# Row shifts turned by TensorE instead of VectorE, and the token scatter moved out of the last head

## The chip, the cores and the metric

The kernel runs on one core of one Trainium2 chip. The time is the device time of one execution in microseconds; 2576.71 us is the median of three executions of the kernel before (2574.29, 2576.71, 2579.56). In the text PE is TensorE (PEld its weight loads), DVE is VectorE, ACT is ScalarE, POOL is GpSimd and SP is SyncE, whose queue issues most DMAs.

## The reference

Two sequences of 2048 tokens with 256 features pass through attention with relative positions, and a top-1 mixture of experts gates the result:

```python
xn = _layernorm(x, axis=-1)
# attention, 16 heads of 16 features, M = 128
content  = jnp.einsum('bhqd,bhkd->bhqk', q, k)
relative = jnp.einsum('bhqd,qkd->bhqk', q, rel_k[idx])      # idx = clip(k - q, -M, M) + M
w = jax.nn.softmax((content + relative) / jnp.sqrt(hd), axis=-1)
s = (w @ v + einsum('bhqk,qkd->bhqd', w, rel_v[idx])) @ Wo.T + bo
# experts: each token goes through the one of 8 experts that its logits pick
out = jnp.einsum('etd,te->td', gelu(xn @ W1) @ W2, one_hot)
x = x + s * silu(out)
```

## The kernel before

There are three stages, each a block that ends only when all engines have finished it. `project` makes the norm, the projections and the routing table (which slot each token takes). `attend` does the attention of 32 pairs of head and sequence; below, such a pair is called a head. `experts` first turns and projects the attention output (L1294, L1301), then runs 39 tiles of 128 tokens through their experts, fetching tokens by the table `slots`.

In `attend` each engine runs the same loop by its own instruction order: a head has 16 steps (one for each block of 128 rows), and the loop counts `off` through them. The object `Step(hb, off - lag)` says which head and row block a job works on at this `off`: the score pass (`ps`, L975) has lag 0, the second pass of transposed scores (`pst`, L984) has lag 18, and the weighting of the values (`pout`, L933) has lag 19. So one step of PE holds jobs for different heads. Its order is: for `u` = 0 to 3 a `ps` and a `pst` matmul of 512 columns; after `u` = 1 one `prel` matmul (L997) and the block of `pout` matmuls (`key_values`); at the end two or three transposes into `pband` (L1011) and two into `psmall` (L1017). `ps` and `pst` have two PSUM buffers each, so `ps` of `u` = 1 waits until DVE has finished the last piece of the step before.

DVE reduces each `ps` piece to row maxima (L1091, L1093) and, after piece 0, copies `psmall` into `pwin_T` (`window`, L1073). ACT takes the exponentials of `pst` (L1151), copies `pband` (L1132, which `pout` waits for), evacuates `prel` (L1140) and computes the band's exponentials (L1162). POOL masks one tile for each step (`left_T`, L847).

Once in four steps (`off % 4`) the row maxima of four blocks are ready. POOL then splits six shift values for each row into bf16 terms in `shb` (L857 to L870, at `off % 4 == 0`). Those have to stand as six extra rows of `q_back`, turned by 90 degrees, before `pst` of that head begins. Before, DVE turned them as 32x32 blocks into `shT` (L1063, at the last piece of `off % 4 == 1`; `shb` is padded to 32 columns for this), and POOL wrote them with four copies, one for each group of 32 partitions, each waiting for the last (L837, at `off % 4 == 2`). There are 4 such groups in each head, 128 in all.

The table that `experts` needs is written by 32 indirect DMAs of POOL, one for each tile of 128 tokens (L908), two in each step of the last head's tail; after the loop SP waits for them and loads the table into `slots` (L779), and the block ends when that has landed.

Of the kernel before, what the change touches and what calls it, by code (L numbers as in the profile page):

```python
# [12 lines left out]
P = 128  # L13
# [502 lines left out]
def attend(nc, io, dram, con, pos_i, slots, attn):  # L516
# [13 lines left out]
    with ExitStack() as ctx:  # L530
# [33 lines left out]

        shb = two("shb", [P, CH, 32], BF16)
        shT = sb("shT", [P, CH, 32], BF16)
# [16 lines left out]
        pnear = psmall[:, 0:NEARW]  # L583

# [22 lines left out]
        rows_link = sem("rows_link")  # L607
# [79 lines left out]
        CONSTS = 20  # L687

        with nc.Block() as block:

            @block.sync
            def _(sp):
                def step(hb, off):
# [28 lines left out]
                    if hb == 1 and off < TILES:  # L722
                        sp.dma_start(dram["x_s"][off * P:(off + 1) * P, 0, :], x_tok[off * P:(off + 1) * P, :]).then_inc(x_copied, 16)
                    if off % CH != 1:
                        return
# [52 lines left out]
                sp.wait_ge(slots_filled, 16 * TILES)  # L778
                sp.dma_start(slots[:, :, :], dram["slots"].rearrange("(t p) k -> p t k", p=P)).then_inc(slots_in, 16)  # L779
# [4 lines left out]
            def _(pool):  # L784
# [3 lines left out]
                for p in range(2):  # L788
                    pool.memset(rel_ends[p][:, :, :], 0.0).then_inc(const_set, 1)
                    pool.memset(shb[p][:, :, :], 0.0).then_inc(const_set, 1)  # L790
# [25 lines left out]
                def step(hb, off):  # L816

                    q = Step(hb, off - 6)
                    if off % CH == 2 and q.valid:
                        pool.wait_ge(rows_tp, q.count(4, q.r + 1))  # L820
                        if q.r == 0:
                            wait(pool, st_mm, q.count(64, -64))

                        left = Step(hb, off - LAG_T - 2)
                        if left.valid:
                            pool.wait_ge(left_ready, left.count(16, left.s + 1))
                        sides = Step(hb, off + LAG_R - 4)
                        pool.wait_ge(sides_done, sides.count(4, sides.r + 1) if sides.valid else NBH * 4)
                        if off % NB == 10:
                            pool.wait_ge(v_built, q.count(1, 1))  # L830
                        if hb == 0:
                            pool.wait_ge(slots_set, 16)
                        rows = q_back[q.par][ROWS:ALLROWS, q.r * CW:(q.r + 1) * CW].rearrange("p (g b c) -> p b g c", g=CH, b=P // 32)
                        for b in range(P // 32):
                            if b > 0:
                                pool.wait_ge(rows_link, q.count(12, 3 * q.r + b))
                            ins = nc.gpsimd.tensor_copy(rows[:, b], shT[32 * b:32 * b + SHIFTS, :, :])  # L837
                            ins.then_inc(rows_link if b < P // 32 - 1 else rows_copied, 1)
                        pool.wait_ge(rows_copied, q.count(4, q.r + 1))

# [9 lines left out]
                    if off % CH == 0 and y.valid:  # L850
# [3 lines left out]
                        t = shb[y.r % 2][:, :, 0:SHIFTS].rearrange("p g (k t) -> p g k t", k=2)  # L854
# [46 lines left out]

                    first = 2 * NB + 3
                    if at_end(hb) and first <= off < first + TILES // 2:
                        if off == first:
                            pool.wait_ge(slots_set, 16)
                        for k in range(2):
                            i = 2 * (off - first) + k
                            pool.indirect_dma_start(out=dram["slots"][:, :], out_offset=bass.IndirectOffsetOnAxis(ap=pos_i[:, i:i + 1], axis=0),  # L908
                                                    in_=tok_i[:, i, :], in_offset=None).then_inc(slots_filled, 16)
# [4 lines left out]
            def _(pe):  # L914
                def step(hb, off):
# [3 lines left out]
                    w = Step(hb, off - LAG_T - 1)  # L919
                    o = Step(hb, off - LAG_O)  # L920
                    ended = Step(hb, off - LAG_T - 2)

# [45 lines left out]
                    for u in range(CH):  # L968
# [21 lines left out]
                        if u == 1 and x.valid:  # L990
# [14 lines left out]
                    if t.valid:  # L1005
# [16 lines left out]
            def _(dve):  # L1022
# [10 lines left out]
                def step(hb, off):  # L1033
# [4 lines left out]
                    shifted = Step(hb, off - 5)  # L1038
# [37 lines left out]
                    for u in range(CH):  # L1076
# [20 lines left out]
                        if u == CH - 1 and off % CH == 1 and shifted.valid:  # L1097
                            shift_rows()
# [16 lines left out]
            def _(act):  # L1115
                def step(hb, off):
# [25 lines left out]
                    if w.valid:  # L1142
                        near_keys()
# [361 lines left out]
```

## Time and profile before

| | |
|---|---|
| median of three executions | 2576.71 us |
| the profiled execution's own time | 2579.56 us |
| its span | 2577.9 us |
| PE busy | 2396.3 us, 93% |
| PE weight loads | 1161.6 us, 45% |
| DVE busy | 1846.1 us, 72% |
| ACT busy | 1677.7 us, 65% |
| POOL busy | 1036.9 us, 40% |
| POOL copies `q_back<-shT` | 148.4 us in 512 |

The attention takes from 157 us to 2198 us of the span, in a steady rhythm; the experts take the rest. Matmuls overlap one another, and the profile models their ends: what a matmul costs is read from the distance between two starts, not from its duration. A bracket behind a row gives the idle time of that engine before the row, and what ended it.

### The profile page before, as it was taken

What the parts mean: (1) busy time and instruction counts of PE and PEld (TensorE: products, weight loads), DVE (VectorE), ACT (ScalarE), POOL (GpSimd) and SP (SyncE); (2) the same over time, 40 slices, a digit from 0 to 9 for tenths busy, and PEclk for the clock granted to TensorE, in tenths of its full rate; (3) what the DMA queues carried; (4) which work ended last, traced back from release to release, by engine and by line L of the source; (5) the groups of instructions that cost most, each with busy time, mean ns of one, the idle gap of its engine ahead of it and who ended that gap; (6) DMA issues with size and microseconds to landing.
All of it is one profiled execution on the core that took longest, in us unless ns stands there. A gap on an engine that the chain in (4) does not pass through costs nothing. (4 is left out here: it accounts for less than half of the span.)

```text
span 2577.9 us, 47614 instructions
## 1 busy us (share of the span) xinstructions
PE 2396.3 (93%) x14704; PEld 1161.6 (45%) x14704; DVE 1846.1 (72%) x5113; ACT 1677.7 (65%) x3898; POOL 1036.9 (40%) x2491
## 2 busy tenths in 40 slices
PE   5838999999999999999999999999999998699998
PEld 3511444444444444444444444444444443566666
DVE  6558888888888888888888888888888881333333
ACT  4523777777777777777777777777777776211211
POOL 1233444444444444444444444444444436133332
PEclk8965999999999999999999999999999999899999
DMA  5568888777777777777777777777777752832221
GB/s 163 169 153 265 254 273 268 228 232 243 240 242 227 242 240 246 240 240 240 245 245 235 236 241 242 237 227 242 238 248 229 238 181 51 301 102 67 67 66 51
DMA packets 351154, 540.98 MB, mean 210 GB/s; under 512 B 30608, under 2 KB 259392, under 8 KB 350912
## 3 DMA queue, kind: packets, MB, share of 16 engines
q1 hardware_dynamic: 336880, 502.76, 62.9%
q0 software_dynamic: 14032, 35.24, 4.7%
q8 instruction: 122, 2.00, 0.3%
q14 instruction: 120, 0.98, 0.1%
HBM read 272.60 MB, written 269.43 MB: 210 GB/s over the span
## 5 line engine op out<-in xcount | busy, mean ns | idle before, releaser
L1093 DVE TENSOR_REDUCE part<-ps 128x1 f32<-128x512 f32 (+3 forms) x2048 | 1185.5, 588 | 365.6 <-PE ps L975 358.1
L1151 ACT ACTIVATE probs_T<-pst 128x512 f32<-128x512 f32 (+3 forms) x2048 | 986.4, 526 | 406.1 <-PE pst L984 402.0
L975 PE MATMUL ps<-k_front,q_front 96*128 96x512 bf16 x2048 | 791.3, 393 | 12.1 <-DVE part L1091 1.9
L933 PE MATMUL pout<-probs_T,v_far 128*32 128x512 f32 (+3 forms) x4864 | 546.9, 534 | 52.7 <-ACT probs_T L1132 38.9
L847 POOL TENSOR_TENSOR left_T<-probs_T,left_mask 128x128 f32<-128x128 f32 x512 | 220.0, 430 | 731.1 <-ACT probs_T L1132 581.5
L975 PEld LDWEIGHTS ps<-k_front,q_front 96*128 96x128 bf16 x2048 | 198.8, 97 | 588.3 <-DVE part L1093 275.6
L984 PE MATMUL pst<-q_back,k_left 102*128 102x512 bf16 (+3 forms) x1024 | 350.5, 344 | 1.7 <-ACT probs_T L1151 1.5
L984 PE MATMUL pst<-q_back,k_right 102*128 102x512 bf16 (+3 forms) x1024 | 348.8, 342 | 2.8 <-issue 2.4
L1162 ACT ACTIVATE band<-band,negm 128x384 f32<-128x384 f32 (+1 forms) x512 | 305.5, 597 | 0.1
L933 PEld LDWEIGHTS pout<-probs_T,v_far 128*32 128x32 f32 x4864 | 171.8, 108 | 287.6 <-issue 261.5
L1091 DVE CUSTOM_DVE_ANT_0 band<-ps,band 128x256 f32<-128x256 f32 (+2 forms) x704 | 299.4, 425 | 0.0
L1140 ACT ACTIVATE rel<-prel 128x257 f32<-128x257 f32 x512 | 209.4, 409 | 85.8 <-PE prel L997 78.3
L1132 ACT ACTIVATE probs_T<-pband 128x384 f32<-128x384 f32 (+1 forms) x512 | 242.4, 474 | 8.2 <-PE pband L1011 8.2
L1011 PE MATMUL pband<-ident,band 128*128 128x128 f32 x1472 | 247.3, 274 | 0.0
L1073 DVE COPY pwin_T<-psmall 128x256 f32<-128x256 f32 x512 | 212.6, 415 | 47.9 <-PE psmall L1017 39.9
L880 POOL TENSOR_TENSOR rel<-rel,zero 128x1016 f32<-128x1016 f32 x128 | 240.8, 1882 | 0.0
L1011 PEld LDWEIGHTS pband<-ident,band 128*128 128x128 f32 x1472 | 185.0, 141 | 108.5 <-issue 26.7
L1017 PE MATMUL psmall<-ident,pwin 128*128 128x128 f32 x1024 | 195.5, 273 | 0.0
L997 PE MATMUL prel<-rel_k,q_front 96*128 96x257 bf16 x512 | 144.3, 282 | 40.3 <-DMA q_front<-q_terms 27.1
L837 POOL COPY q_back<-shT 6x128 bf16<-6x128 bf16 x512 | 148.4, 290 | 49.2 <-POOL rel L880 9.8
L1323 PE MATMUL ph<-w,xsT 128*128 x312 | 146.7, 593 | 1.2 <-DVE xsT L1419 1.2
L1340 PE MATMUL py<-w,hT 128*128 x624 | 141.2, 379 | 1.8 <-DVE hT L1425 1.8
(160 smaller groups left out, 2128.9 us busy)
## 6 DMA issues: line engine op xcount, KB each, us to landing
rel_scores<-rel SPq DMA_DIRECT2D x128, 1024.0 KB, 8.2
band_probs<-band SPq DMA_DIRECT2D x128, 768.0 KB, 3.9
pwin<-band_probs SPq DMA_DIRECT2D x128, 512.0 KB
band<-rel_scores SPq DMA_DIRECT2D x64, 768.0 KB, 6.6
band<-rel_scores SPq DMA_DIRECT2D x64, 576.0 KB, 5.2
w<-in_w_dram SPq DMA_DIRECT2D x16, 1024.0 KB, 14.4
band<-rel_scores SPq DMA_DIRECT2D x64, 128.0 KB, 5.9
q_terms<-terms SPq DMA_DIRECT2D x48, 128.0 KB
```

The lines of the kernel that those rows point to most:

```text
L847: nc.gpsimd.tensor_tensor(left_T[:, w.s, :], own, left_mask[:, :], ALU.mult).then_inc(left_ready, 1)
L880: nc.gpsimd.tensor_tensor(sides, ends.unsqueeze(3).to_broadcast([P, CH, 2, M - 1]), zero_sides, ALU.add).then_inc(sides_done, 1)
L933: return nc.tensor.matmul(pout[32 * g:32 * g + 32, c0:c1], values, probs, start=first, stop=False, skip_group_check=True)
L975: nc.tensor.matmul(ps1[u % 2][:, :], q_front[a.par][:, a.s * P:(a.s + 1) * P], k_front[a.par][:, u * CW:(u + 1) * CW], start=True, stop=Tr ...
L984: mm = nc.tensor.matmul(pst[u % 2][:, c0:c1], k[:, t.s * P:(t.s + 1) * P], q_back[t.par][:, u * CW + c0:u * CW + c1], start=True, stop=True)
L1011: mm = nc.tensor.transpose(pband[:, (i - t.s + 1) * P:(i - t.s + 2) * P], band[t.par][:, i, b * P:(b + 1) * P], con["ident"][:, :])
L1073: nc.vector.tensor_copy(pwin_T[:, :, w.s * P:(w.s + 1) * P], pnear.rearrange("p (b c) -> p b c", b=2)).then_inc(winT_evac, 1)
L1091: ins = nc.vector.tensor_tensor_reduce(dst, src, dst, 1.0, LOWEST, ALU.add, ALU.max, peak)
L1093: ins = nc.vector.tensor_reduce(peak, src, AX_X, ALU.max)
L1132: nc.scalar.activation(probs_T[w.s % 2][:, c0:c1], pband[:, c0 - b0:c1 - b0], ACT.Copy).then_inc(bandT_evac, 1)
L1151: ins = nc.scalar.activation(probs_T[t.s % 2][:, u * CW + c0:u * CW + c1], pst[u % 2][:, c0:c1], ACT.Exp, scale=SCALE)
L1162: nc.scalar.activation(band[y.par][:, y.s, c0:c1], band[y.par][:, y.s, c0:c1], ACT.Exp, bias=negm[y.par][:, y.s:y.s + 1], scale=SCALE).the ...
```

## The change

- The four-column-group turn moves from DVE to PE: four bf16 transposes of `shb` (now 6 columns wide) into a part of the PSUM bank of `psmall` that was free (`prow`), right behind `prel` at `u == 1` of the steps with `off % 4 == 2`.
- Since `prow` lies in the bank of `psmall`, PE first waits for DVE's copy of that bank (`winT_evac`) in the same step, for the shifts (`shift_ready`), and for the evacuation of the group before (`rows_copied`). At the end of the step the `psmall` transposes wait for `rows_copied` too.
- ACT copies the turned rows into `q_back` in one instruction, behind the evacuation of `prel`. POOL's four copies and DVE's turn are gone, with two memsets at the start.
- The 32 indirect DMAs of POOL go to the first 32 steps of `hb == 1` (the third and fourth head), one in each step, and SP loads `slots` at `hb == 2`, `off == 2`.

```diff
+        prow = psmall[0:SHIFTS, NEARW:512].bitcast(BF16)
...
+                    if hb == 2 and off == 2:
+                        sp.wait_ge(slots_filled, 16 * TILES)
+                        sp.dma_start(slots[:, :, :], dram["slots"].rearrange("(t p) k -> p t k", p=P)).then_inc(slots_in, 16)
...
                 loop(step)
-                sp.wait_ge(slots_filled, 16 * TILES)
-                sp.dma_start(slots[:, :, :], dram["slots"].rearrange("(t p) k -> p t k", p=P)).then_inc(slots_in, 16)
...
-                    q = Step(hb, off - 6)
-                    if off % CH == 2 and q.valid:
-                        pool.wait_ge(rows_tp, q.count(4, q.r + 1))
...
-                        for b in range(P // 32):
-                            if b > 0:
-                                pool.wait_ge(rows_link, q.count(12, 3 * q.r + b))
-                            ins = nc.gpsimd.tensor_copy(rows[:, b], shT[32 * b:32 * b + SHIFTS, :, :])
-                            ins.then_inc(rows_link if b < P // 32 - 1 else rows_copied, 1)
...
-                    if at_end(hb) and first <= off < first + TILES // 2:
...
+                    if hb == 1 and off < TILES:
+                        if off == 0:
                             pool.wait_ge(slots_set, 16)
...
+                        pool.indirect_dma_start(out=dram["slots"][:, :], out_offset=bass.IndirectOffsetOnAxis(ap=pos_i[:, off:off + 1], axis=0),
+                                                in_=tok_i[:, off, :], in_offset=None).then_inc(slots_filled, 16)
...
+                    def shift_rows():
+
+                        pe.wait_ge(shift_ready, y.count(4, y.r + 1))
+                        wait(pe, rows_copied, y.count(4, y.r))
+                        if w.valid:
+                            wait(pe, winT_evac, w.count(16, w.s + 1))
+                        for g in range(CH):
+                            mm = nc.tensor.transpose(prow[0:SHIFTS, g * P:(g + 1) * P], shb[y.r % 2][:, g, :], con["ident_bf"][:, :])
+                        mm.then_inc(rows_tp, 1)
...
+                        if u == 1 and off % CH == 2 and y.valid:
+                            shift_rows()
                         if u == (2 if w.s == 0 else 1) and w.valid:
                             key_values()
...
+                        if off % CH == 2 and y.valid:
+                            pe.wait_ge(rows_copied, y.count(4, y.r + 1))
...
-                    def shift_rows():
-                        dve.wait_ge(shift_ready, shifted.count(4, shifted.r + 1))
-                        wait(dve, rows_copied, shifted.count(4, shifted.r))
-                        nc.vector.transpose(shT[:, :, :].rearrange("p g k -> p (g k)"), shb[shifted.r % 2][:, :, :].rearrange("p g k -> p (g k)")).then_inc(rows_tp, 1)
...
+                    def shift_rows():
+
+                        act.wait_ge(rows_tp, shifted.count(4, shifted.r + 1))
+                        nc.scalar.activation(q_back[shifted.par][ROWS:ALLROWS, shifted.r * CW:(shifted.r + 1) * CW], prow, ACT.Copy).then_inc(rows_copied, 1)
```

PE before, in a step with `off % 16 == 6` of the steady part, from its first `ps` to the `ps` behind the `pout` block (the words in brackets are the semaphores that the instruction waits for):

```order
L975 MATMUL ps_0<-k_front,q_front 128x512 [waits s1_used]
L984 MATMUL pst<-q_back,k_right 128x384 [waits exp_done]
L975 MATMUL ps_1<-k_front,q_front 128x512 [waits s1_used]
L984 MATMUL pst<-q_back,k_left 128x256 [waits exp_done]
L997 MATMUL prel<-rel_k,q_front 128x257 [waits r_evac]
L933 MATMUL pout<-probs_T,v_far 32x512 [waits bandT_evac,exp_done]
L933 MATMUL pout<-probs_T,v_far 32x512 x3
L975 MATMUL ps_0<-k_front,q_front 128x512 [waits s1_used]
```

The same place in the changed kernel:

```order
L957 MATMUL ps_0<-k_front,q_front 128x512 [waits s1_used]
L966 MATMUL pst<-q_back,k_right 128x384 [waits exp_done]
L957 MATMUL ps_1<-k_front,q_front 128x512 [waits s1_used]
L966 MATMUL pst<-q_back,k_left 128x256 [waits exp_done]
L979 MATMUL prel<-rel_k,q_front 128x257 [waits r_evac]
L902 MATMUL psmall<-ident_bf,shb 6x128 [waits winT_evac,rows_copied,shift_ready]
L902 MATMUL psmall<-ident_bf,shb 6x128 x3
L915 MATMUL pout<-probs_T,v_far 32x512 [waits bandT_evac,exp_done]
L915 MATMUL pout<-probs_T,v_far 32x512 x3
L957 MATMUL ps_0<-k_front,q_front 128x512 [waits s1_used]
```

Four small matmuls and a wait for DVE, ACT and POOL now stand ahead of the `pout` block.

ACT in the changed kernel, in a step with `off % 4 == 2`: the copy of the turned rows stands between the evacuation of `prel` and the third exponential.

```order
L1135 ACTIVATE probs_T<-pst 128x512 [waits st_mm]
L1119 ACTIVATE rel<-prel 128x257 [waits ends_done,rel_out1,r_mm]
L1124 ACTIVATE q_back<-psmall 6x512 [waits rows_tp]
L1135 ACTIVATE probs_T<-pst 128x384 [waits st_mm]
```

POOL in the changed kernel, in the first steps of `hb == 1`: an indirect DMA now ends each step, and the `q_back` copies that stood ahead of a `left_T` are gone.

```order
L822 TENSOR_TENSOR left_T<-probs_T,left_mask 128x128 [waits bandT_evac]
L812 TENSOR_TENSOR rel_ends<-rel,zero 128x4x2 [waits r_evac]
L855 TENSOR_TENSOR rel<-rel,zero 128x4x2x127
L879 DMA slot_tokens<-tok_i,pos_i 4992x2
L822 TENSOR_TENSOR left_T<-probs_T,left_mask 128x128 [waits bandT_evac]
L879 DMA slot_tokens<-tok_i,pos_i 4992x2
```

## Rows read from the trace of the kernel before

**Rows 1.** Busy time by stretch; columns: PE, PEld, DVE, ACT, POOL, PE clock, DMA share

```profile
1000.00:1700.00 700.00, 680.29 (x4602) 303.96 (x4599) 573.59 (x1632) 547.76 (x1296) 304.36 (x805) 1.00 0.76 238
```

**Rows 2.** Timeline of PE, DVE, ACT, `off % 16 == 14`; columns: start, duration in us

```profile
1512.37 0.38 PE L975 MATMUL ps<-k_front,q_front 96*128 96x512 bf16 x1
...
1512.80 0.08 DVE L1091 DVE_READ_ACCUMULATOR2_ANT part<- 128x1 f32 x1
1512.80 0.31 DVE L1063 STREAM_TRANSPOSE shT<-shb 128x128 bf16<-128x128 bf16 x1
...
1512.94 0.39 PE L975 MATMUL ps<-k_front,q_front 96*128 96x512 bf16 x1
1513.03 0.65 DVE L1093 TENSOR_REDUCE part<-ps 128x1 f32<-128x512 f32 x1
...
1513.59 1.06 PE L933 MATMUL pout<-probs_T,v_far 128*32 128x512 f32 x8
1513.61 0.41 DVE L1073 COPY pwin_T<-psmall 128x256 f32<-128x256 f32 x1
...
1514.59 0.39 PE L975 MATMUL ps<-k_front,q_front 96*128 96x512 bf16 x1
...
1515.02 0.89 DVE L1093 TENSOR_REDUCE part<-ps 128x1 f32<-128x512 f32 x2 [0.40 <-PE ps L975]
1515.18 0.77 ACT L1151 ACTIVATE probs_T<-pst 128x384 f32<-128x384 f32 x2 [0.54 <-PE pst L984]
```

**Rows 3.** Timeline of PE and DVE, the step with `off % 16 == 2`

```profile
1527.53 1.06 PE L933 MATMUL pout<-probs_T,v_far 128*32 128x512 f32 x8
...
1527.60 0.42 DVE L1073 COPY pwin_T<-psmall 128x256 f32<-128x256 f32 x1
```

**Rows 4.** Timeline of PE, DVE and ACT, the step with `off % 16 == 6`

```profile
1543.88 0.38 PE L975 MATMUL ps<-k_front,q_front 96*128 96x512 bf16 x1
...
1544.31 0.68 DVE L1093 TENSOR_REDUCE part<-ps 128x1 f32<-128x512 f32 x1
...
1544.46 0.49 ACT L1132 ACTIVATE probs_T<-pband 128x384 f32<-128x384 f32 x1
...
1544.90 0.41 DVE L1073 COPY pwin_T<-psmall 128x256 f32<-128x256 f32 x1
...
1545.10 1.06 PE L933 MATMUL pout<-probs_T,v_far 128*32 128x512 f32 x8 [0.23 <-ACT probs_T L1132]
```

**Rows 5.** Timeline of PE and DVE, the step with `off % 16 == 10`

```profile
1499.14 0.41 DVE L1073 COPY pwin_T<-psmall 128x256 f32<-128x256 f32 x1
...
1499.29 1.06 PE L933 MATMUL pout<-probs_T,v_far 128*32 128x512 f32 x8
```

**Rows 6.** Timeline of PE, two places with a 128-column bf16 matmul

```profile
1504.11 0.22 PE L984 MATMUL pst<-q_back,k_left 102*128 102x128 bf16 x1
1504.17 0.38 PE L975 MATMUL ps<-k_front,q_front 96*128 96x512 bf16 x1
...
1532.31 0.22 PE L984 MATMUL pst<-q_back,k_left 102*128 102x128 bf16 x1
...
1532.46 0.64 PE L933 MATMUL pout<-left_T,rv_left 128*32 128x512 f32 x4
```

**Rows 7.** Groups of the page, section 5; columns: busy us, mean ns, idle before

```profile
L1011 PEld LDWEIGHTS pband<-ident,band 128*128 128x128 f32 x1472 | 185.0, 141 | 108.5 <-issue 26.7
```

**Rows 8.** Timeline from the end of the attention to the experts

```profile
2194.36 0.95 POOL L908 DMA_INDIRECT slot_tokens<-tok_i,pos_i  x1 [0.30 <-issue]
...
2197.68 0.42 DVE L1110 TENSOR_TENSOR attn<-prel,rden 128x256 f32<-128x256 f32 x1
2198.44 0.36 SPq L779 DMA_DIRECT2D slots<-slot_tokens  x1
2204.31 0.37 SPq L1243 DMA_DIRECT2D wo<-in_woT_dram  x1
```

**Rows 9.** DMA issues: size, median us from issue to landing

```profile
slots<-slot_tokens SPq DMA_DIRECT2D x1, 39.0 KB, 5.4
```

More of the change, by code:

```diff
@@ L563, in attend @@
         sh = sb("sh", [P, CH, 2], F32)
-        shb = two("shb", [P, CH, 32], BF16)
-        shT = sb("shT", [P, CH, 32], BF16)
+        shb = two("shb", [P, CH, SHIFTS], BF16)
         rden = sb("rden", [P, NB], F32)
@@ L606, in attend @@
         rows_tp = sem("rows_tp")
-        rows_link = sem("rows_link")
         rows_copied = sem("rows_copied")
@@ L685, in near_columns @@
             return bl[0] * P, (bl[-1] + 1) * P
-        CONSTS = 20
+        CONSTS = 18
         with nc.Block() as block:
@@ L789, in _ @@
                     pool.memset(rel_ends[p][:, :, :], 0.0).then_inc(const_set, 1)
-                    pool.memset(shb[p][:, :, :], 0.0).then_inc(const_set, 1)
                     pool.memset(rel[p][:, :, 0:1], 0.0).then_inc(const_set, 1)
@@ L816, in step @@
                 def step(hb, off):
-                    q = Step(hb, off - 6)
-                    if off % CH == 2 and q.valid:
-                        pool.wait_ge(rows_tp, q.count(4, q.r + 1))
[L821 to L833, printed above, removed]
-                        for b in range(P // 32):
-                            if b > 0:
-                                pool.wait_ge(rows_link, q.count(12, 3 * q.r + b))
-                            ins = nc.gpsimd.tensor_copy(rows[:, b], shT[32 * b:32 * b + SHIFTS, :, :])
-                            ins.then_inc(rows_link if b < P // 32 - 1 else rows_copied, 1)
-                        pool.wait_ge(rows_copied, q.count(4, q.r + 1))
                     w = Step(hb, off - LAG_T - 1)
@@ L853, in step @@
                         four = slice(4 * y.r, 4 * y.r + 4)
-                        t = shb[y.r % 2][:, :, 0:SHIFTS].rearrange("p g (k t) -> p g k t", k=2)
+                        t = shb[y.r % 2][:, :, :].rearrange("p g (k t) -> p g k t", k=2)
                         pool.wait_ge(rmax_ready, g + 1)
@@ L900, in step @@
                         pool.dma_start(dram["slots"].rearrange("(t p) k -> p t k", p=P), empty[:, :, :]).then_inc(slots_set, 16)
-                    first = 2 * NB + 3
-                    if at_end(hb) and first <= off < first + TILES // 2:
-                        if off == first:
+                    if hb == 1 and off < TILES:
+                        if off == 0:
                             pool.wait_ge(slots_set, 16)
[L906 to L909, printed above, removed]
+                        pool.indirect_dma_start(out=dram["slots"][:, :], out_offset=bass.IndirectOffsetOnAxis(ap=pos_i[:, off:off + 1], axis=0),
+                                                in_=tok_i[:, off, :], in_offset=None).then_inc(slots_filled, 16)
                 loop(step)
@@ L919, in step @@
                     w = Step(hb, off - LAG_T - 1)
+                    y = Step(hb, off - 6)
                     o = Step(hb, off - LAG_O)
                     ended = Step(hb, off - LAG_T - 2)
+                    def shift_rows():
[6 more added lines that the diff above has]
+                        mm.then_inc(rows_tp, 1)
                     def turn_back():
@@ L1037, in step @@
                     last = Step(hb, off - 1)
-                    shifted = Step(hb, off - 5)
                     four = slice(4 * last.r, 4 * last.r + 4)
@@ L1096, in step @@
                             window()
-                        if u == CH - 1 and off % CH == 1 and shifted.valid:
-                            shift_rows()
                         if last.valid and last.g == CH - 1 and u < 3:
@@ L1120, in step @@
                     y = Step(hb, off - 5)
+                    shifted = Step(hb, off - 6)
                     w = Step(hb, off - LAG_T - 1)
@@ L1156, in step @@
                             relative()
+                        if u == 1 and off % CH == 2 and shifted.valid:
+                            shift_rows()
                     if y.valid:
```

## The prediction, written before the changed kernel had run

> **What bounds the kernel now.** I read the busy times by stretch first. From 1000 to 1700 us, in the middle of the attention, PE is busy 680 of 700 us at a granted clock of 1.00, the higher of its two levels (2.4 GHz), DVE 574, ACT 548 and POOL 304 [rows 1]. So the reader should see PE as the engine that sets the rhythm, DVE as one that follows closely, and POOL as far from it. Then I read the timeline of single steps, because a share says nothing of where a wait hurts. In the step of [rows 2] DVE stands idle for 0.40 us before its third reduction, until PE has sent the `ps` behind the `pout` block, and ACT for 0.54 us before its third exponential. Both wait for PE, and PE is held by neither there. In [rows 4] `pout` waits 0.23 us for ACT's copy of `pband`. So whatever puts off `pout` puts off the `ps` and `pst` behind it, and everything on DVE and ACT that follows. I found no idle time behind `pout` that could take it up: the next `ps` with a wait is that of `u` = 1, which waits for DVE's last piece, and that piece hangs on the same `ps`.
>
> **The turn on DVE and the copies on POOL, removed.** The turn takes 0.31 us on DVE, but the next reduction starts 0.23 us after it began [rows 2]; with the 0.40 us idle later in the step it lay beside PE's work. POOL's four copies, 148 us in all on the page, lie on an engine that is 43% busy here [rows 1]. I cost both removals at nothing by themselves. They matter only in how early DVE's copy of `psmall` ends.
>
> **The new wait on PE.** The transposes stand behind `prel` and ahead of `pout`, and wait for DVE's copy of `psmall` in the same step. How far is that copy behind `pout` now? In [rows 2] it ends at 1513.61 + 0.41 = 1514.02, and `pout` started at 1513.59: 0.43 us. In [rows 3] it is 1528.02 against 1527.53: 0.49. In [rows 4] 1545.31 against 1545.10: 0.21. In [rows 5] 1499.55 against 1499.29: 0.26. These four are the steps of one head, and together 1.39 us.
>
> DVE comes earlier without its turn, but no earlier than PE's data allow: a reduction starts 0.43 us after the `ps` it reads (1514.59 to 1515.02 in [rows 2]). In [rows 2] the reduction could start at 1512.37 + 0.43 = 1512.80 instead of 1513.03, a gain of 0.23. In [rows 4] 1543.88 + 0.43 = 1544.31 is when it starts already, a gain of 0. For the other two I take the middle, 0.12 each: 0.47 for a head.
>
> From the end of DVE's work to the matmul that waits for it is 0.06 us (1512.88 to 1512.94 in [rows 2]).
>
> **The transposes themselves.** The trace before has no bf16 transpose. The nearest row is a bf16 matmul of 128 columns: the next start comes 0.06 us later, and a `pout` behind its own waits 0.15 us later [rows 6]. So four transposes and the step to `pout` take 3 x 0.06 + 0.15 = 0.33 us. The low end is 0.24, if the switch to `pout` is hidden. The high end comes from a weight load that is not hidden: the dearest one is 0.14 us [rows 7], which makes each of four 0.14 dearer, 0.89. I take 0.33, as it is the row of the same type and size.
>
> The delay of `pout` over a head's four steps is 1.39 - 0.47 + 4 x 0.06 + 4 x 0.33 = 2.48 us. It falls due in 31 rounds of four: there are 128 groups, and in the first four the loop has no `pout` and no `psmall` yet. 31 x 2.48 = 76.9 us, all on the path by the first paragraph.
>
> A rule of the Trainium skill speaks to this wait (PSUM — Partial Sum Buffer, section "PSUM bank collisions raise a hardware error"): guard PSUM by bank, not by address, as two engines may not touch one bank at once. No row of the kernel before shows a collision; by the rule the wait cannot be left off as long as `prow` shares the bank. With a bank of its own, `pout` would be put off only by the transposes.
>
> **ACT's copy, added.** The nearest row is its copy of 384 columns of `pband`, 0.49 us [rows 4]; by columns 512 take 0.65 us (an estimate). It stands between the evacuation of `prel` and the third exponential, where ACT idles for 0.54 us now [rows 2], and PE's delay widens that gap by half a microsecond. I cost it at nothing. If the gap were not widened, 0.65 - 0.54 = 0.11 us of each group would show, 14 us. PE's second wait, for this copy ahead of the `psmall` transposes, comes two `ps` and two `pst` later; it is met by then.
>
> **The wait for POOL's shifts.** Their chain begins at `off % 4 == 0` and PE asks two steps later. It costs nothing; in the four groups of the first head, where `pout` isn't there, a late chain could cost 1 us in all.
>
> **The scatter and the table.** Before, DVE ended the last head at 2198.10, SP then issued the load of `slots` at 2198.44, it landed 5.4 us later [rows 9], and the experts' first DMA was issued at 2204.31, 0.47 us after the landing (2203.84) [rows 8]. Now DVE is last: 2198.10 + 0.47 = 2198.57, a gain of 5.7 us. Nothing of the experts can begin ahead of the block's end, so all of it counts. The scatter's own 32 DMAs lay beside PE's work in the tail.
>
> In `hb == 1` each costs POOL 0.95 + 0.30 us [rows 8]; with 304 of 700 us busy [rows 1], 1.6 us of a step of 3.8 us, POOL reaches 2.9. It fits. What is queued behind it on POOL is `left_T` and the sides of `rel`, each used a step or more later. SP's wait for the scatter at `hb == 2` comes behind another wait of SP for POOL, so it is met; its load of 5.4 us [rows 9] shares DMA engines that are 76% busy [rows 1], once. Ends: nothing and 5 us for both moves; I take 1.
>
> **The sum.** 2579.56 (the profiled execution) + 76.9 - 5.7 + 1 = 2651.8. The profiled execution was 2.85 us above the median of the runs, so against the median I expect 2649 us, 2.8% slower.
>
> **The rivals.**
> *Absorbed.* PE is not at its limit, and the wait and the transposes fall into slack. For it: `pout` already waits for ACT in some steps, 0.23 us in [rows 4], and matmul ends are modelled. Against it: DVE and ACT both idle for want of PE behind `pout` [rows 2]. Only the tail's gain would remain, 2576.7 - 5.7 + 1 = 2572 us, faster. It decides if the copy of `psmall` ends before `prel` is through. The Trainium skill (Trainium Kernel Development and Optimization, section "Best Practices") says to judge PE by its weight loads, not by its matmul time; by that PE is at 304 of 700 us [rows 1] and has room, which is what this rival needs. I hold that an engine can hold all others up by its order alone.
> *Transposes alone.* DVE without its turn runs ahead, so that the wait for its copy is met, and PE pays 3 x 0.06 + 0.06 = 0.24 us in 124 groups, 30 us: 2576.7 + 30 - 4.7 = 2602 us. Against it: DVE's start is tied to PE's `ps`, not to its own turn [rows 4].
> *Everything dear.* Weight loads of 0.14 us are not hidden, and a wait for DVE takes the 0.15 us that ACT's takes (1544.95 to 1545.10, [rows 4]): 31 x (1.39 - 0.47 + 4 x 0.15 + 4 x 0.89) = 157 us, 2730 us.
> *The scatter stalls `hb == 1`.* The DMAs behind busy queues hold POOL, and `rel` comes late: 5 to 20 us on top of any case.
>
> **How the numbers follow.** Forecast 0.77, absorbed 0.06, transposes alone 0.07, everything dear 0.06, the scatter's stall on top of the forecast 0.04. The forecast's own ends: with gains of 0.23 in all four steps and 0.24 for the transposes, 31 x (1.39 - 0.92 + 0.24 + 0.96) = 52 us, 2624; with no gain and half of the weight load exposed, 0.61, 31 x (1.39 + 0.24 + 2.44) = 126 us, 2698. To leave no more than 2 in 10 out I take 2608 to 2688. What counts as a change is 0.2%, about 5 us. Faster 0.06, same 0.01, slower 0.93.
>
> **What would show it.** In the changed trace, in steps with `off % 4 == 2`: PE idle behind `prel`, ended by DVE's copy of `psmall`; four transposes some 0.06 us apart; `pout` 0.5 to 0.7 us later in the step than before; a head period longer by 2.5 us; DVE and ACT idle longer behind it by as much; ACT's copy about 0.65 us long; and the experts' first DMA half a microsecond behind DVE's last row. I am wrong if `pout` is delayed and the head's period is not, if the four transposes are far apart, or if the heads of `hb == 1` are longer than the others.

## The result and the profile after

The changed kernel takes 2635.48 us, the median of four executions (2635.24 to 2641.53), against 2578.1 us of four of the kernel before on the same chip. The ratio is 1.023, 95% interval 1.0211 to 1.025: 2.3% slower. I had forecast 2649, 2.8% slower. The profiled execution took 2641.73 us, with a span of 2640.0 us against 2577.9.

The busy time by stretch of the changed kernel, which answers to [rows 1] (columns as there):

```profile
1000.00:1700.00 700.00, 665.72 (x4617) 300.81 (x4616) 546.30 (x1528) 552.38 (x1294) 238.65 (x595) 1.00 0.74 231
```

The clock is the same, 1.00. PE has fallen from 680 to 666 busy us, DVE from 574 to 546 and POOL from 304 to 239; ACT has 4.6 us more with its new copies. PE is busy for less of the time, and yet the time is longer: that is what waiting looks like in this view, and the timeline has to say where. This is the step with `off % 16 == 14`, which answers to [rows 2] (start and duration in us; some rows left out):

```profile
1563.02 0.38 PE L957 MATMUL ps<-k_front,q_front 96*128 96x512 bf16 x1
...
1563.46 0.69 DVE L1073 TENSOR_REDUCE part<-ps 128x1 f32<-128x512 f32 x1
...
1564.05 0.27 PE L979 MATMUL prel<-rel_k,q_front 96*128 96x257 bf16 x1
1564.06 0.41 DVE L1053 COPY pwin_T<-psmall 128x256 f32<-128x256 f32 x1
...
1564.59 0.23 PEld L902 LDWEIGHTS psmall<-ident_bf,shb 128*6 128x6 bf16 x4 [0.66 <-issue]
1564.62 0.33 PE L902 MATMUL psmall<-ident_bf,shb 128*6 128x128 bf16 x3 [0.30 <-DVE pwin_T L1053]
...
1564.75 0.63 PE L915 MATMUL pout<-probs_T,v_far 128*32 128x512 f32 x3
1564.79 0.22 PE L902 MATMUL psmall<-ident_bf,shb 128*6 128x128 bf16 x1
...
1565.32 0.58 ACT L1124 ACTIVATE q_back<-psmall 6x512 bf16<-6x512 bf16 x1
1565.80 0.39 PE L957 MATMUL ps<-k_front,q_front 96*128 96x512 bf16 x1
...
1566.22 0.89 DVE L1073 TENSOR_REDUCE part<-ps 128x1 f32<-128x512 f32 x2 [1.15 <-PE ps L957]
1566.39 0.76 ACT L1135 ACTIVATE probs_T<-pst 128x384 f32<-128x384 f32 x2 [0.49 <-PE pst L966]
```

Counted from the step's first `ps`, the next `ps` behind the `pout` block comes at 2.78 us; in [rows 2] it was 2.22 (1514.59 - 1512.37). DVE's wait for it grew from 0.40 to 1.15 us. DVE's copy of `psmall` ends at 1564.47 and the first transpose starts 0.15 us later. Starts of `pout` can't be compared here to a few hundredths: the fourth transpose is shown at 1564.79, behind a `pout` that follows it in the program. I therefore read the cost of the block from its first transpose to the next `ps`, 1.18 us, against 1.00 us from `pout` to `ps` in [rows 2]: 0.18 us for four transposes.

The step with `off % 16 == 6`, which answers to [rows 4]:

```profile
1595.75 0.38 PE L957 MATMUL ps<-k_front,q_front 96*128 96x512 bf16 x1
...
1596.78 0.41 DVE L1053 COPY pwin_T<-psmall 128x256 f32<-128x256 f32 x1
...
1597.34 0.33 PE L902 MATMUL psmall<-ident_bf,shb 128*6 128x128 bf16 x3 [0.60 <-DVE pwin_T L1053]
...
1598.51 0.39 PE L957 MATMUL ps<-k_front,q_front 96*128 96x512 bf16 x1
```

The copy ends 1.44 us behind the step's start, as in [rows 4] (1545.31 - 1543.88 = 1.43), and PE waits for it. The two groups that the change added:

```profile
L1124 ACT ACTIVATE q_back<-psmall 6x512 bf16<-6x512 bf16 x128 | 74.8, 584 | 3.9 <-PE psmall L902 0.6
...
L902 PE MATMUL psmall<-ident_bf,shb 128*6 128x128 bf16 x512 | 49.9, 220 | 55.0 <-DVE pwin_T L1053 55.0
```

And two lines of the waits (us in total, times, longest):

```profile
DVE part L1073 <- PE ps L957: 438.8, 644, 15.4
...
PE psmall L902 <- DVE pwin_T L1053: 55.0, 123, 0.7
```

PE waits 55.0 us in 123 places for DVE's copy: that is 0.45 us each. Not all of this is new idle time: in the step above PE waits 0.60 us, and in [rows 4] it already waited 0.23 us for ACT at the same place. What the new wait really costs, the runs below show. The four steps of a head with `off % 4 == 2` are longer by 0.67, 0.54, 0.48 and 0.55 us (in the steady part 6.40, 4.63, 4.08 and 4.04 us against 5.73, 4.09, 3.60 and 3.49), the twelve others by nothing. The head's period went from 61.11 to 63.36 us, +2.25.

The end of the attention, which answers to [rows 8] (timeline of DVE and SP's queue):

```profile
2266.19 0.42 DVE L1088 TENSOR_TENSOR attn<-prel,rden 128x256 f32<-128x256 f32 x1
2266.90 0.37 SPq L1229 DMA_DIRECT2D wo<-in_woT_dram  x1
```

From DVE's last row to the experts' first DMA 0.71 us, where it was 6.63 (2204.31 - 2197.68). And one thing that I had not counted: over the last 16 steps of the tail, marked by POOL's `left_T`, 49.15 us pass instead of 54.72.

For the comparisons below I cut each profiled execution at the same marks: from the first `ps` of the first head to that of the second (h0), the median period of a head in the steady part, the 16 intervals between the last 17 `left_T` (tail), and from the start of the last `attn` row to the experts' first DMA (end). The first of these differs by chance, 57.5 to 63.9 us between executions of all kernels; the others hardly do where no scatter stands in the tail. Where it does, the tail differs too: 54.72, 52.69 and 51.71 us in the three profiled executions with the old scatter, and that of the kernel before is the longest. The medians of kernels with the same marks lie up to 3.4 us apart (changed, load_late, pool_busy), so less than that is not read from them.

| kernel | median us | h0 | period | tail | end |
|---|---|---|---|---|---|
| before | 2574 to 2578 | 59.72 | 61.11 | 54.72 | 6.63 |
| changed | 2635.48 | 63.11 | 63.36 | 49.15 | 0.71 |
| turn_only | 2648.34 | 62.98 | 63.36 | 52.69 | 6.23 |
| wait_only | 2626.72 | 61.51 | 62.73 | 51.71 | 6.67 |
| band_bank | 2590.6 | 58.55 | 61.83 | 49.33 | 0.71 |
| double_turn | 2665.4 | 61.68 | 64.25 | 49.14 | 0.71 |
| load_late | 2638.86 | 60.83 | 63.36 | 49.15 | 0.71 |
| pool_busy | 2638.54 | 63.90 | 63.36 | 49.14 | 0.71 |
| pool_longer | 2638.37 | 59.54 | 63.36 | 51.25 | 2.71 |
| spread | 2638.24 | 60.38 | 63.36 | 49.15 | 3.33 |
| scatter_only | 2572.42 | 58.31 | 61.11 | 49.07 | 0.71 |
| scatter_later | 2567.2 | 57.53 | 61.11 | 49.07 | 0.71 |
| scatter_thin | 2562.89 | 61.32 | 61.11 | 49.08 | 0.71 |

### The profile page after: what moved, and what is told of

The parts are those of the page before. It is cut to its first block and busy times, and to the rows that moved or that the text cites. A ratio compares the mean times of both kernels' runs of the same rounds, so it can differ in the third digit from the quotient of the medians.

```text
span 2640.0 us, 47807 instructions
## 1 busy us (share of the span) xinstructions
PE 2420.9 (92%) x15216; PEld 1184.1 (45%) x15216; DVE 1828.1 (69%) x4985; ACT 1749.4 (66%) x4026; POOL 884.5 (34%) x1977
## 5 line engine op out<-in xcount | busy, mean ns | idle before, releaser
L1073 DVE TENSOR_REDUCE part<-ps 128x1 f32<-128x512 f32 (+3 forms) x2048 | 1189.5, 591 | 457.8 <-PE ps L957 438.8
L1003 PEld LDWEIGHTS psmall<-ident,pwin 128*128 128x128 f32 x1024 | 127.2, 140 | 0.0
```

Of the source, the lines that this page charges most:

```text
L1073: ins = nc.vector.tensor_reduce(peak, src, AX_X, ALU.max)
```

## Experiments on the turn

My theory after the result: the turn and the scatter are two changes that add up, and in the turn the wait for DVE's copy weighs more than the four transposes.

**turn_only** is the changed kernel with the scatter and the load of the table back in their old places.

```diff
-                    if hb == 1 and off < TILES:
+                    first = 2 * NB + 3
+                    if at_end(hb) and first <= off < first + TILES // 2:
...
                 loop(step)
+                sp.wait_ge(slots_filled, 16 * TILES)
+                sp.dma_start(slots[:, :, :], ...)
```

> The changed kernel with POOL's scatter and SP's load of the table put back to the last head's tail, as before: the turn on PE alone. The profiled run of the changed kernel had gained 73.7 us on the one before by the last head's first full step and then lost 11.6 us of that in the tail and at the change to the experts. Theory: the turn costs all of the 73.7 us (of which 2 us at the start look like noise) and the scatter's move gives all of the 11.6 back. Then this kernel takes 2648 to 2651 us, against 2635.5 for the changed one. Rival: part of the 11.6 us is the turn's own (POOL has no copies left in the tail, PE idles less); then it takes 2640 to 2645 us.

Measured: 2648.34 us (2645.78 to 2652.28), ratio 1.0288 (1.0266 to 1.031). This is what the theory forecast. The period is that of the changed kernel, 63.36, and tail and end are long again. The turn alone costs 2.9%; the scatter's move gave back some 13 us of it by the medians, 9 us by the two marks (52.69 - 49.15 + 6.23 - 0.71 = 9.1).

**wait_only** is the kernel before with PE's wait alone: no transposes, DVE's turn and POOL's copies as before.

```diff
+                        if u == 1 and off % CH == 2 and w.valid and Step(hb, off - 6).valid:
+                            wait(pe, winT_evac, w.count(16, w.s + 1))
```

> The kernel before with one wait more and nothing else: in the steps with off % 4 == 2 PE waits for DVE's copy of psmall (winT_evac of this step) behind prel and ahead of the pout block. No transposes on PE, DVE and POOL do the turn as before. Theory: the place of the wait is most of the cost. The copy ends 0.43, 0.49, 0.21 and 0.26 us behind the old start of pout, and in the changed kernel PE started 0.15 us behind its end: 1.39 + 0.60 = 1.99 us for a head, 31 times, 62 us: 2638 us. Rival: the four transposes and their loads are the cost; then this kernel stays within 10 us of 2577.

Measured: 2626.72 us (2621.62 to 2629.39), ratio 1.0195 (1.0173 to 1.0216), period 62.73, +1.62. That is 52 us more than the 2574.26 of the kernel before beside it, where I had expected 62: the direction is right and the size too big. The rows of PE and DVE in its step with `off % 16 == 14` show why:

```profile
1562.53 0.42 DVE L1075 COPY pwin_T<-psmall 128x256 f32<-128x256 f32 x1
...
1563.01 1.06 PE L933 MATMUL pout<-probs_T,v_far 128*32 128x512 f32 x8 [0.48 <-DVE pwin_T L1075]
```

`pout` starts 0.06 us after the copy ends, where I had put in 0.15. The sum is then what [rows 2 to 5] gave, 1.39 + 4 x 0.05 to 0.06 = 1.6. A wait and nothing else, no instruction added, makes this kernel 1.95% slower.

**band_bank** is the changed kernel with the turned rows in the bank of `pband`, whose copy by ACT `pout` waits for anyway.

```diff
-        prow = psmall[0:SHIFTS, NEARW:512].bitcast(BF16)
+        prow = pband[0:SHIFTS, 0:256].bitcast(BF16)
...
-                            wait(pe, winT_evac, w.count(16, w.s + 1))
+                            wait(pe, bandT_evac, w.count(16, w.s + 1))
```

The wait for `rows_copied` at the end of the step goes with it, ahead of the transposes into `pband`.

> The changed kernel with prow in the bank of pband instead of that of psmall: the transposes wait for ACT's copy of pband, which pout waits for anyway, and not for DVE; the pband transposes at the end of the step wait for rows_copied, not those of psmall. The same four transposes, the same copy on ACT. Theory: the wait for DVE goes and the transposes remain, 0.055 us apart, 0.13 to 0.22 us in 124 groups: 16 to 27 us on the kernel before, less the 11.6 of the scatter: 2581 to 2592 us. Rival: what costs are the transposes and the way they break up PE's stream, wherever they stand: 2620 us or more.

Measured: 2590.6 us (2590.33 to 2591.34), ratio 1.0062 (1.0043 to 1.008), period 61.83: +0.72, or 0.18 us for each group, as the theory had it. PE's rows in the step with `off % 16 == 6`:

```profile
1558.38 0.49 ACT L1111 ACTIVATE probs_T<-pband 128x384 f32<-128x384 f32 x1
...
1558.82 0.41 DVE L1053 COPY pwin_T<-psmall 128x256 f32<-128x256 f32 x1
...
1559.01 0.33 PE L902 MATMUL pband<-ident_bf,shb 128*6 128x128 bf16 x3 [0.23 <-ACT probs_T L1111]
...
1560.18 0.39 PE L957 MATMUL ps<-k_front,q_front 96*128 96x512 bf16 x1
```

The transposes now start 0.22 us before DVE's copy ends (1559.23), and PE waits the 0.23 us for ACT that [rows 4] have too. Of the 2.25 us, 1.53 are gone by choosing another bank. The prediction cited a rule of the Trainium skill (PSUM — Partial Sum Buffer, section "PSUM bank collisions raise a hardware error"), to guard by bank. No run here puts that rule to the test, as every kernel keeps a wait for the bank's reader. What the runs show is the price of the choice: the same four transposes cost 2.25 or 0.72 us a head, by whose reader they have to wait out.

**double_turn** makes each block of four transposes twice.

```diff
-                        for g in range(CH):
+                        for g in [*range(CH), *range(CH)]:
```

> The changed kernel with each block of four transposes made twice, to the same place. It prices a transpose by itself. Theory: the second four come 0.055 us apart as the first three steps did, 0.22 us for each of 128 groups, all on the path: 0.88 us for each head, 28 us in all, 2663. Rival: a transpose costs more than the distance of its start from the one before says (its weight load of the next one isn't hidden behind the earlier one): 0.4 to 0.6 us for each group, 50 us or more, 2685. Second rival: the time is not on the path at all, 2635.

Measured: 2665.4 us (2662.67 to 2667.61), ratio 1.0354 (1.0339 to 1.0368), 26.5 and 26.9 us above load_late and pool_busy, which ran beside it; the theory had 28. The period is longer by 0.89: 16 transposes at 0.056 us. A transpose of six columns is priced by the distance of starts, 0.055 us, and not by its mean of 220 ns in the group above; the weight load of an added one is hidden.

## Experiments on the scatter

**scatter_only** is the kernel before with the scatter at `hb == 1`, two DMAs in each of the steps with `off % 4` of 2 and 3, and the load at `hb == 2`. POOL waits for the DMAs of the four steps before ahead of its copies into `q_back`. That wait comes with this edit: the changed kernel has none like it, and the copies do not read the table.

```diff
+                        if hb == 1 and off > 2:
+                            pool.wait_ge(slots_filled, 16 * CH * (off // CH))
...
+                    if hb == 1 and off % CH >= 2:
```

> The kernel before with only the scatter moved to the third and fourth head and the table loaded at hb == 2; DVE and POOL keep the turn. POOL sends two of the scatter's DMAs in each step with off % 4 of 2 and 3 and waits for them before its next copies into q_back. Theory: 5.9 us less between the last row of DVE and the experts' first DMA, and 5.6 us less over the last 16 steps, as seen in the changed kernel's trace: 2576.7 - 11.5 = 2565 us. Rival one: only the load's wait counts, as I had forecast: 2571 us. Rival two: in the steady part the scatter costs POOL, and through its copies PE, more than it gives: 2575 us or above.

Measured: 2572.42 us (2565.2 to 2575.05), ratio 0.9987 (0.9976 to 0.9997). That is 1.8 us below the kernel before beside it, and the forecast of 2565 us failed. In the profiled execution tail and end gave 5.65 + 5.92 us, but the three heads from h2 on took 3.9, 0.6 and 0.15 us more. The timeline of POOL shows where:

```profile
324.39 1.34 POOL L842 COPY q_back<-shT 6x128 bf16<-6x128 bf16 x4 [5.28 <-DMA slot_tokens<-tok_i,pos_i]
```

The last of those four DMAs had been issued by 311.4; only 13 us later had all four landed. In these heads SP also copies the input into `x_s`, tile by tile. These terms add up to a gain of some 7 us, the medians show 1.8. Part of the difference is that the tail of 54.72 us is the longest of the three on record, and the experts took 377.4 us in this execution, against 373.6 before; the rest stays open.

**scatter_later** does the same one stage later, at `hb == 2`, with the load at `hb == 3`.

> The kernel before with only the scatter and the load of the table moved, as in the run scatter_only, but one stage later: the 32 indirect DMAs at hb 2 (the fifth and sixth head) and the load at hb 3. In scatter_only the heads h2 to h5 lost 3.9 + 0.6 + 0.15 = 4.7 us, because POOL's q_back copies waited 5.3 and 1.6 us for the landing of the DMAs, in the same heads in which SP also copies the input tile by tile. Theory: the landing was late because of those copies; at hb 2 there are none, the copies find the DMAs landed, and that loss falls to under 1 us. The gain in the tail and at the block's end stays at 5.6 + 5.9 us. Time 9 to 12 us below before. Rival: the landing of the scatter is slow by itself, 13 us once; then the loss of 4 to 5 us comes again in heads h4 to h6 and the time is 6 to 7 us below before at best, as scatter_only.

Measured: 2567.2 us (2562.72 to 2572.04), ratio 0.9969 (0.9959 to 0.9979). That is 7.4 us below the kernel before, for a forecast of 9 to 12. The copies waited at most 1.5 us, 4.3 us in all (scatter_only: 5.3 and 9.0). The loss in the heads is 2.4 us, between the two theories: the longest waits came only in the stage with SP's copies, but four DMAs within two steps still land late for the wait ahead of the next copies.

**scatter_thin** has two DMAs in each fourth step only, right behind the copies, over `hb` 2 and 3, and the load at `hb == 4`. Against scatter_later:

```diff
-                    if hb == 2 and off % CH >= 2:
+                    if hb in (2, 3) and off % CH == 2:
```

> The kernel before with the scatter moved as in scatter_later, but thinner: two DMAs in each fourth step, right behind POOL's q_back copies, over hb 2 and 3, and the load at hb 4. In scatter_later POOL's copies still waited 0.7 to 1.3 us for the landing of four DMAs, and the heads around it lost 2.4 us. Theory: with one step more to land, and half as many, those waits go, and the heads lose 0 to 1 us. The gain at the end stays 11.5 us. Time 10 to 12 us below before, ratio 0.9953 to 0.9965. Rival: the loss in the heads comes from POOL's time for the DMAs, not from the waits, and stays at 2 us or more; ratio 0.997.

Measured: 2562.89 us (2560.74 to 2570.29), ratio 0.9949 (0.9935 to 0.9963). No copy waits for a DMA any more, and the heads take what they take before. POOL's rows:

```profile
445.03 1.33 POOL L842 COPY q_back<-shT 6x128 bf16<-6x128 bf16 x4 [0.24 <-PE pst L988]
447.02 1.03 POOL L912 DMA_INDIRECT slot_tokens<-tok_i,pos_i  x1 [0.15 <-issue]
448.35 0.96 POOL L912 DMA_INDIRECT slot_tokens<-tok_i,pos_i  x1 [0.30 <-issue]
461.80 1.34 POOL L842 COPY q_back<-shT 6x128 bf16<-6x128 bf16 x4 [0.24 <-POOL v_far L892]
```

It is 12.6 us below the kernel before, slightly more than the theory's 10 to 12. This version beats both kernels: 0.5% faster than before, and the turn stays on DVE and POOL.

**load_late** is the changed kernel with SP's load after the loop again.

> The changed kernel, but SP loads the table after the loop, as before; the scatter stays at hb 1. It splits the gain of 11.6 us at the end of the attention. Theory: the barrier costs 5.9 us by the load alone and the tail's pace depends on the scatter alone. So from attn to the experts' first DMA 6.2 to 6.7 us instead of 0.71, the last 16 left_T still in 49.1 us, and the time 5.5 to 6 us above the changed kernel: 2641. Rival: the tail's pace hangs on the load or on chance; then the last 16 take 52 to 55 us again, and the time is 10 us or more above the changed kernel.

Measured: 2638.86 us (2636.5 to 2641.34), ratio 1.0247 (1.0233 to 1.0261). Both theories fell: the end stayed at 0.71 us. SP runs ahead of the other engines at the end of its loop, and the load went out long before the attention was over:

```profile
2236.50 0.50 SPq L777 DMA_DIRECT2D slots<-slot_tokens  x1
2264.20 0.37 SPq L1228 DMA_DIRECT2D wo<-in_woT_dram  x1
```

So it was never the place of the load in SP's program that cost 5.9 us, but the late scatter, whose last DMA SP has to wait for before it can load.

**pool_busy** is the changed kernel with two products of 128x500 on POOL in each step of the tail, of no use to the result.

```diff
+                        for k in range(2):
+                            wait(pool, busy_sem, 2 * (off - 2 * NB - 3) + k)
+                            nc.gpsimd.tensor_tensor(spare[:, :], spare[:, :], spare[:, :], ALU.mult).then_inc(busy_sem, 1)
```

> The changed kernel, with two products of 128x500 of POOL added in each of the 16 steps of the tail, where the scatter's DMAs stood before; about 1 us each, of no use to the result, no DMA. With the scatter in the tail the last 16 left_T took 51.7 to 54.7 us, without it 49.1 to 49.3. Theory A: it was POOL's time (1.25 us for each DMA) that slowed the steps; then the last 16 take 52 to 55 us here too, and the time is 3 to 6 us above the changed kernel. Theory B: it was the transfers themselves, which hold up nothing that a POOL product holds up; then they take 49 to 50 us, and the time is that of the changed kernel within 1 us.

Measured: 2638.54 us (2637.74 to 2641.06), ratio 1.0248 (1.0234 to 1.0262), tail 49.14, as theory B has it. But POOL's round, what it does in one step of the tail, was 0.43 us for `left_T` and 2.12 for the products, only just below the shortest step of 2.60, which left the question open. So I formed a theory on the round, and made it longer than the step.

**pool_longer** has products of 128x640.

> As pool_busy, with products of 128x640 instead of 128x500. In pool_busy POOL's round in the tail was 0.43 + 2.12 us, under the shortest step of 2.60 us, and nothing slowed. With the scatter there, POOL's round was 0.17 + 1.01 + 0.30 + 0.96 + 0.44 = 2.88 us, back to back, in a row of steps that take 2.60 to 2.72 us without it. ACT waits for the left_T of the step before ahead of its exponentials. Theory: POOL's round was the bound of those steps. The products of 640 columns take about 1.36 us each, a round of 3.14 us: no step shorter than that, the last 16 left_T in 53 to 54 us instead of 49.1, the time 4 to 4.5 us above the changed kernel. Rival: POOL's round binds nobody, the transfers did; then 49.1 again.

Measured: 2638.37 us (2635.7 to 2640.32), ratio 1.0244 (1.023 to 1.0258), tail 51.25. POOL's round was 2.93 us, as long as with the scatter, and POOL did run behind, by 2.1 us at the end. The steps of the others did not: DVE's last 17 copies of `psmall` lay 49.65 us apart in all, as in the changed kernel (55.21 in the kernel before). The theory fell. The 2.0 us at the end are POOL's last products, which outlive the attention.

**spread** has the scatter in the last head, one DMA in each of 32 steps up to the old last step, and the load after the loop.

```diff
+                    first = NB + 3
+                    if at_end(hb) and first <= off < first + TILES:
```

> The changed kernel, but the scatter stands in the last head again, one DMA in each of 32 steps up to the same last step as before, and SP loads the table after the loop. It splits the gain at the end of the attention into POOL's round and the wait for the last DMA and the load. Theory: with one DMA a step POOL's round is 1.6 us and binds no step, so the last 16 left_T take 49.1 to 49.4 us as in the changed kernel, while from attn to the experts' first DMA 6.2 to 6.7 us come back, since the last DMA is issued as late as before. Time 5.5 to 6.5 us above the changed kernel. Rival: any DMA of the scatter in the tail slows the steps; then the last 16 take 52 us or more and the time is 9 us or more above the changed kernel.

Measured: 2638.24 us (2637.34 to 2641.64), ratio 1.0243 (1.0229 to 1.0257). The tail took 49.15 us with 16 of the DMAs in it, as the theory had it, though its reason, POOL's round, was refuted by pool_longer. Of the end only 2.6 us came back, not 5.5, and the forecast of the time failed with it (2.8 us above the changed kernel, not 5.5 to 6.5):

```profile
2257.72 1.01 POOL L880 DMA_INDIRECT slot_tokens<-tok_i,pos_i  x1 [0.16 <-issue]
...
2260.61 0.36 SPq L777 DMA_DIRECT2D slots<-slot_tokens  x1
...
2262.53 0.42 DVE L1089 TENSOR_TENSOR attn<-prel,rden 128x256 f32<-128x256 f32 x1
...
2265.86 0.37 SPq L1230 DMA_DIRECT2D wo<-in_woT_dram  x1
```

The load goes out 2.9 us behind the last DMA, and 5.25 us later the experts begin. In [rows 8] it was 4.1 and 5.9 us. The path at the end is last DMA, its landing, load, its landing; DVE lies beside it.

**What is left open in the tail.** `left_T` is POOL's own mark, so for the other engines I take the same 16 steps by DVE's copies of `psmall`. With two indirect DMAs in a row in each step they took 55.21, 52.93 and 52.05 us (before, turn_only, wait_only); with one DMA (spread), or with as much plain work on POOL (pool_longer), they took 49.65, as without any. The waits of 2150 to 2196 us of the kernel before have entries that have no releaser, on engines that have nothing to do with the scatter:

```profile
DVE pwin_T L1073 <- issue: 5.2, 2, 3.0
PE pst L984 <- issue: 2.4, 4, 0.8
ACT probs_T L1151 <- issue: 2.4, 4, 0.9
```

In the same stretch of pool_longer none of the three is there, and in spread only one of 0.4 us on ACT. What holds PE, ACT and DVE for up to 0.9 us while pairs of indirect DMAs are issued, no run here shows.

## Why the prediction was right or wrong, point by point

**The turn: the mechanism was right.** The wait for DVE's copy on PE, ahead of `pout`, went into the time in full. No other step of the head got shorter (rival "absorbed" fell), DVE's start was tied to PE's `ps` (rival "transposes alone" fell), and no four weight loads of 0.14 us showed (rival "everything dear" fell, though its 0.15 us for the wait came true). The first rival leaned on the Trainium skill (Trainium Kernel Development and Optimization, section "Best Practices"). The page's sentence is on how far TensorE is from its roofline, by MFU, the share of its peak that the matmuls reach, and by the weight loads. From it the rival took that a wait would be absorbed, and that does not follow: PE's weight loads fill 301 of 700 us in the changed kernel, and still the waits before 124 blocks came out in the time. The view that says so is who idles for PE: DVE waited 358.1 us for PE's `ps` before the change, and 438.8 us after it.

**The terms of the sum**, for one head:

| term | predicted | measured |
|---|---|---|
| copy's end behind `pout`, before | 1.39 | 1.39 |
| DVE earlier without its turn | -0.47 | -0.45 (0.15, 0, 0.10, 0.20) |
| DVE's end to the first transpose, 4 times | 0.24 | 0.60 (0.15 each) |
| transposes and the step to `pout`, 4 times | 1.32 | 0.72 (0.18 each) |
| sum | 2.48 | 2.26 (period +2.25) |

The four values in the second row are those of the steps with `off % 16` of 2, 6, 10 and 14.

Two terms were mis-sized, with opposite signs. The latency of 0.06 us holds for a `pout` that waits for DVE (wait_only), but ahead of the transposes it was 0.15. I had read it between a reduction and a `ps`. In the step with `off % 16 == 14` the first weight load of the transposes starts at 1564.59, 0.12 us behind the copy's end, and the first transpose 0.03 us behind the load; in wait_only the first load of `pout` and `pout` itself start together. So 0.03 us of the 0.09 lie between load and transpose, and what holds the load back by the rest no run shows. And of the 0.33 us for the transposes, the 0.15 for the step to `pout` came on top only in my sum: the row I took it from ([rows 6], 1532.31 to 1532.46) is a `pout` behind a `pst` of 128 columns, and the block behind the transposes shows 0.18 for all four. Both together, 2.48 for 2.25, are 7.1 us too much over 31 rounds.

**The first head.** I counted nothing for its four groups, and 1 us at most. The first three took 0.47, 0.48 and 0.47 us more (steps of 3.45, 3.34 and 3.49 us against 2.98, 2.86 and 3.02 in wait_only, which has no transposes), 1.4 us together. PE runs at the lower of its clock's levels there, as the row of the changed kernel from 180 to 230 us shows in its clock column:

```profile
180.00:230.00 50.00, 30.80 (x68) 5.76 (x66) 31.44 (x82) 10.87 (x23) 10.22 (x22) 0.50 0.93 203
```

A clock of 0.50 is 1.2 GHz. The third of these blocks lies at 238 us, and from 236 to 241 us the clock is 0.50 as well. Four more transposes in double_turn cost 0.42 to 0.43 us there, twice the 0.22 of the steady part.

**ACT's copy** took 0.584 us, not 0.65, and was hidden as said: ACT still waits 0.49 us for `pst` behind it.

**The scatter and the table.** The gain at the end was 5.9 us for a forecast of 5.7, though by another reason than the load's place (load_late). I had hung SP's load on DVE's last row, as the two lie 0.34 us apart in [rows 8]. In spread the load goes out 1.9 us ahead of DVE's last row and 2.9 us behind the last DMA: it follows the DMA. That the two came so close together in the kernel before, and my number so close to the measured one, was luck. The step that failed is "the scatter's own 32 DMAs lay beside PE's work in the tail": without them the tail was 5.6 us shorter in the profiled pair, and 2.4 to 3.3 us by DVE's copies if wait_only and turn_only stand for the old scatter. In `hb == 1` the DMAs cost 0.3 us in the third head of the changed kernel and nothing later (in load_late 1.0 us in the fourth head), about the 1 us taken; the rival of a stall fell for the changed kernel. In scatter_only it came true, by the wait that this edit puts ahead of POOL's copies.

**The sum.** In the profiled pair the heads cost 73.7 us from the first `ps` to the last (61.5 of them in 27 steady ones, and 3.4 in the first, of which some 2 are chance), for 76.9 + 1; tail and end gave 11.4, for 5.7; the first `ps` came 0.3 later and the experts took 0.5 less. That makes 62.1 us, the difference of the spans. Both misses made my time too long; by the medians the difference was 57.4 us, where I had 72. The 4.7 us between 62.1 and 57.4 are no term of the turn: the profiled execution of the changed kernel was its slowest, 6.3 us above the median, that of the kernel before 1.5 above.

## What to carry to other kernels

Ahead of an engine that others wait for, the price of an added block is first the wait it brings and only then its instructions: here 1.5 of 2.25 us a head were the wait for one bank's reader, and the same block in a bank whose reader PE waits for anyway cost 0.7. No run has the block behind `pout`, where DVE's copy has ended, so what that place would cost is not shown. Read where the awaited work ends within the step, not how busy either engine is. Work that a barrier waits for should have its last DMA early, thinly spread; moved without the turn, with two DMAs in each fourth step, it was the only part of this change that gained (0.5%).

## What the runs showed of the hardware

- A wait of PE for DVE's semaphore takes 0.05 to 0.06 us ahead of a `pout`, and 0.15 us ahead of the first bf16 transpose; for ACT's 0.14 to 0.15 us ahead of either. Why DVE's differs by what follows is open.
- Four bf16 transposes of 128x6 cost 0.18 to 0.22 us at a clock of 1.00 and 0.43 us at 0.50.
- An indirect DMA of one tile's 128 tokens holds POOL for 0.96 to 1.1 us. Four of them had landed only 13 us after the last one's end, once, while SP copied the input; in spread, one in each step, SP's load went out 2.9 us after the last one's start.
- Pairs of indirect DMAs slowed PE's, ACT's and DVE's steps by 2.4 to 5.6 us in 16 steps, one by one they slowed nothing; the cause is open.
